# Graph attention: bias moved into the source rows by a matmul, ReLU folded into the scaling, GpSimd's two node operations removed

### What does this kernel compute?

```python
N, E, D, H, C = (1250, 12500, 768, 4, 192)          # 20000 edges are passed in, plus N self loops

def gat_conv(x, src, dst, W, a_src, a_dst, b):
    h = (x @ W).reshape(N, H, C)
    as_n = (h * a_src).sum(-1)
    ad_n = (h * a_dst).sum(-1)
    e = jax.nn.leaky_relu(as_n[src] + ad_n[dst], 0.2)
    m = jax.ops.segment_max(e, dst, num_segments=N)
    p = jnp.exp(e - m[dst])
    s = jax.ops.segment_sum(p, dst, num_segments=N)
    alpha = p / (s[dst] + 1e-16)
    out = jax.ops.segment_sum(alpha[:, :, None] * h[src], dst, num_segments=N)
    return out.reshape(N, H * C) + b
...
x1 = jax.nn.relu(x @ W_ah + b_ah)
xs = [jax.nn.relu(gat_conv(x1, src, dst, W, a_s, a_d, b)) for W, a_s, a_d, b in (...three layers...)]
node_emb = jnp.concatenate(xs, axis=1)
return jax.nn.relu(node_emb @ W_out + b_out)
```

### Which lines change?

The three biases are loaded in the lift block, on 33 partitions, and VectorE splits each into a rounded high part (partition 0) and a remainder (partition 32) in a tile of 64 partitions that is zero elsewhere. For each half of each tile of h one more matmul adds ones x bias parts to the accumulation; TensorE waits for the parts ahead of the 30 tiles. In the graph block the scaling on VectorE also takes the maximum with 0, GpSimd's two operations and its bias load go away, and SyncE's queue issues the stores.

```diff
@@ lift
+        BP = 64
+        bias_parts = sb("bias_parts", [BP, GL, D], F32R)
+        bias_raw = (ho[0:33, 0], ho[0:33, 1], junk[0:33, 0:D])
+        bias_ones = sb("bias_ones", [BP, T], F32R)
...
@@ lift, sync: after the loads of w, before those of arow
                 for i in range(GL):
+                    sp.dma_start(bias_raw[i], BIAS[i].partition_broadcast(33)).then_inc(bias_in, 16)
+                for i in range(GL):
...
@@ lift, gpsimd
+                e.memset(bias_parts[:].bitcast(F32), 0.0).then_inc(bias_zero, 1)
+                e.memset(bias_ones[:].bitcast(F32), 1.0).then_inc(bias_zero, 1)
...
@@ lift, tensor
                 e.wait_ge(mt_ok, NT)
+                e.wait_ge(bias_ok, GL)
...
                                     for x, y in ((xs, HIGH[l]), (xs, low), (xl, HIGH[l])):
-                                        ins = e.matmul(bank[0:T, c * 512:c * 512 + HALF], x[:, p, k], y[:, k, c * HALF:(c + 1) * HALF],
-                                                       start=(k == 0 and x is xs and y is HIGH[l]), stop=(k == KT - 1 and x is xl))
+                                        e.matmul(bank[0:T, c * 512:c * 512 + HALF], x[:, p, k], y[:, k, c * HALF:(c + 1) * HALF],
+                                                 start=(k == 0 and x is xs and y is HIGH[l]), stop=False)
+                                ins = e.matmul(bank[0:T, c * 512:c * 512 + HALF], bias_ones[:],
+                                               bias_parts[:, layer, c * HALF:(c + 1) * HALF], start=False, stop=True)
...
@@ lift, vector: ahead of its first other work
+                e.wait_ge(bias_in, 16 * GL)
+                e.wait_ge(bias_zero, 2)
+                for i, raw in enumerate(bias_raw):
+                    e.tensor_copy(bias_parts[0:1, i], raw[0:1]).then_inc(bias_hi, 1)
+                    e.tensor_copy(bias_parts[32:33, i], raw[32:33]).then_inc(bias_hi, 1)
+                e.wait_ge(bias_hi, 2 * GL)
+                for i, raw in enumerate(bias_raw):
+                    e.tensor_tensor(bias_parts[32:33, i], raw[32:33], bias_parts[32:33, i].bitcast(F32), ALU.subtract).then_inc(bias_ok, 1)
...
@@ graph, sync
-                for i, b in enumerate((g.gnn_b0, g.gnn_b1, g.gnn_b2)):
-                    sp.dma_start(bias[:, i * D:(i + 1) * D], b.partition_broadcast(T)).then_inc(b_in, 16)
...
+                def send(n, p):
+                    sp.wait_ge(sc_ok, n + 1)
+                    sp.dma_start(nodes[:, :, bass.ds(n, 1), :].rearrange("p t i c -> p t (i c)"), node[:, p]).then_inc(sent[p], 16)
+
                 with sp.Fori(0, GI // 2 - 1) as i:
                     for p in range(2):
...
                         fetch(i * 2 + p + 2, p)
+                        send(i * 2 + p, p)
...
@@ graph, gpsimd
-                        e.wait_ge(sc_ok, n + 1)
-                        e.tensor_tensor(node[:, p], node[:, p], bias[:, bass.ds(n * GC, GC)].unsqueeze(1).to_broadcast([T, NT, GC]),
-                                        ALU.add).then_inc(bi_ok, 1)
...
-                        e.tensor_scalar(node[:, p], node[:, p], 0.0, None, ALU.max).then_inc(node_ok, 1)
...
-                        e.dma_start(nodes[:, :, bass.ds(n, 1), :].rearrange("p t i c -> p t (i c)"), node[:, p]).then_inc(sent[p], 16)
...
@@ graph, vector
-                        ins = e.tensor_scalar(node[:, p, d], raw[:, d, 0:GC], rec[:, d:d + 1], None, ALU.mult)
+                        ins = e.tensor_scalar(node[:, p, d], raw[:, d, 0:GC], rec[:, d:d + 1], 0.0, ALU.mult, ALU.max)
```

More of the change, by code:

```diff
@@ L760, in lift @@
         ho = sb("ho", [T, 2, D])
+        BP = 64
+        bias_parts = sb("bias_parts", [BP, GL, D], F32R)
+        bias_raw = (ho[0:33, 0], ho[0:33, 1], junk[0:33, 0:D])
+        bias_ones = sb("bias_ones", [BP, T], F32R)
+        bias_in, bias_zero, bias_hi, bias_ok = sem("bias_in"), sem("bias_zero"), sem("bias_hi"), sem("bias_ok")
+        BIAS = (g.gnn_b0, g.gnn_b1, g.gnn_b2)
         A, B, C = ps("A", [128, 3 * 512]), ps("B", [128, 3 * 512]), ps("C", [128, 2, 512])
@@ L1025, in graph @@
         ring = sb("ring", [T, RING, N])
-        bias = sb("bias", [T, GI * GC])
         node = sb("node", [T, 2, NT, GC])
@@ L1032, in graph @@
         acc = ps("acc", [128, 5, 512])
-        cnt_in, b_in = [sem(f"cnt_in{q}") for q in range(NT // 2)], sem("b_in")
-        started = sem("started")
-        den_ok, rec_ok, sc_ok, bi_ok = sem("den_ok"), sem("rec_ok"), sem("sc_ok"), sem("bi_ok")
+        cnt_in = [sem(f"cnt_in{q}") for q in range(NT // 2)]
+        den_ok, rec_ok, sc_ok = sem("den_ok"), sem("rec_ok"), sem("sc_ok")
         uv_in = [sem("uv_in0"), sem("uv_in1")]
@@ L1039, in graph @@
         ones_ok, loop_ok = sem("ones_ok"), sem("loop_ok")
-        a_ok, t_ok, e_ok, p_ok, mm, acc_out, node_ok, dve = (
-            sem(n) for n in ("a_ok", "t_ok", "e_ok", "p_ok", "mm", "acc_out", "node_ok", "dve"))
+        a_ok, t_ok, e_ok, p_ok, mm, acc_out = (
+            sem(n) for n in ("a_ok", "t_ok", "e_ok", "p_ok", "mm", "acc_out"))
         with nc.Block() as block:
@@ L1054, in _ @@
                         "(t p n) o -> p t (n o)", p=T, n=N)).then_inc(cnt_in[q], 16)
-                for i, b in enumerate((g.gnn_b0, g.gnn_b1, g.gnn_b2)):
-                    sp.dma_start(bias[:, i * D:(i + 1) * D], b.partition_broadcast(T)).then_inc(b_in, 16)
                 fetch(1, 1)
+                nodes = g.node.rearrange("(t p) (i c) -> p t i c", p=T, c=GC)
+                def send(n, p):
+                    sp.wait_ge(sc_ok, n + 1)
+                    sp.dma_start(nodes[:, :, bass.ds(n, 1), :].rearrange("p t i c -> p t (i c)"), node[:, p]).then_inc(sent[p], 16)
                 with sp.Fori(0, GI // 2 - 1) as i:
@@ L1062, in _ @@
                         fetch(i * 2 + p + 2, p)
+                        send(i * 2 + p, p)
                 sp.dma_start(wo_raw[:].rearrange("p c k n -> p (c k) n"), weight_view(g.gnn_W_out)[:, 0:2 * KC]).then_inc(wo_in, 16)
+                for p in range(2):
+                    send(GI - 2 + p, p)
+                for s in sent:
+                    sp.wait_ge(s, 16 * GI // 2)
                 sp.wait_ge(wo_in, 16)
@@ L1069, in _ @@
                 e.memset(h[:, :, :, GC:HC], 1.0).then_inc(ones_ok, 1)
[L1070 to L1074, removed]
-                        e.wait_ge(sc_ok, n + 1)
-                        e.tensor_tensor(node[:, p], node[:, p], bias[:, bass.ds(n * GC, GC)].unsqueeze(1).to_broadcast([T, NT, GC]),
-                                        ALU.add).then_inc(bi_ok, 1)
-                        e.wait_ge(bi_ok, n + 1)
-                        e.sem_inc(started, 1)
-                        e.tensor_scalar(node[:, p], node[:, p], 0.0, None, ALU.max).then_inc(node_ok, 1)
-                        e.wait_ge(node_ok, n + 1)
-                        e.sem_inc(started, 1)
-                        e.dma_start(nodes[:, :, bass.ds(n, 1), :].rearrange("p t i c -> p t (i c)"), node[:, p]).then_inc(sent[p], 16)
-                for s in sent:
-                    e.wait_ge(s, 16 * GI // 2)
             @block.scalar
```

### What did one profiled run look like?

The page is one execution under the profiler, slowest core; times in us unless marked ns, Lnnn a source line. Parts: engine busy times, 40 slices in busy tenths (PEclk is TensorE's granted clock), DMA queues, the critical chain, the costliest instruction groups (busy, mean ns, idle before and its releaser), DMA issues. The chain is left out here.

```text
span 3424.7 us, 39817 instructions
## 1 busy us (share of the span) xinstructions
PE 2594.2 (76%) x14187; PEld 2234.6 (65%) x14187; DVE 1923.5 (56%) x3031; ACT 1116.7 (33%) x2133; POOL 843.7 (25%) x450
## 2 busy tenths in 40 slices
PE   2988888860086973688888479699969988899576
PEld 1757766760045973688888379644458988888576
DVE  4834444510075996588888432434357887778242
ACT  1124443400001110466666211111135765567121
POOL 2334444434401641033333300010021022210001
PEclk9999999985597986899999799899989999999798
DMA  3021111120042322322222233320010000000302
GB/s 138 10 49 10 10 14 5 7 41 1 1 153 84 115 73 76 122 72 73 72 72 91 71 115 106 119 79 14 18 39 2 17 17 17 17 0 1 118 20 62
DMA packets 177664, 181.26 MB, mean 53 GB/s; under 512 B 80215, under 2 KB 142797, under 8 KB 176942
## 3 DMA queue, kind: packets, MB, share of 16 engines
q1 hardware_dynamic: 83969, 141.04, 12.4%
q0 software_dynamic: 77664, 25.19, 4.5%
q10 hardware_dynamic: 15934, 13.88, 1.3%
HBM read 130.79 MB, written 48.81 MB: 52 GB/s over the span
## 5 line engine op out<-in xcount | busy, mean ns | idle before, releaser
L1195 PE MATMUL gr_acc<-gr_h,gr_ring 125*125 125x193 f32 x2400 | 436.4, 346 | 142.8 <-DVE gr_ring L1158 136.4
L1195 PEld LDWEIGHTS gr_acc<-gr_h,gr_ring 125*125 125x125 f32 x2400 | 424.7, 201 | 154.6 <-DVE gr_ring L1158 104.7
L351 POOL DMA_INDIRECT edge_table<-edge_add,edge_cell x160 | 324.1, 2025 | 440.3 <-DMA edge_table<-edge_add,edge_cell 407.3
L1130 DVE SCALAR_TENSOR_TENSOR gr_ring<-gr_vb,as,gr_ring 125x1250 f32<-125x1250 f32 x120 | 225.7, 1882 | 66.9 <-ACT gr_ring L1096 66.9
L1969 ACT ACTIVATE at_A<-at_S,at_nmax 125x416 f32<-125x416 f32 x360 | 213.8, 611 | 66.6 <-DVE at_nmax L2008 66.6
L2015 DVE TENSOR_TENSOR at_pl<-at_S,at_ph 125x375 fp32r<-125x375 f32 x360 | 190.2, 582 | 62.0 <-ACT at_ph L1962 61.9
L984 DVE CUSTOM_DVE_ANT_0 li_junk<-li_cnt,li_maskT 125x1250 f32<-125x1250 f32 x120 | 219.6, 1830 | 9.0 <-DMA li_cnt<-score_rows 5.2
L1693 PE MATMUL ro_PR<-ro_basis,ro_stage 128*125 128x512 f32 x480 | 213.5, 596 | 0.0
L1158 DVE SCALAR_TENSOR_TENSOR gr_ring<-gr_ring,gr_cnt 125x1250 f32<-125x1250 f32 x120 | 210.8, 1757 | 0.0
L844 PE MATMUL li_A<-xnT,li_wa 128*128 128x512 f32 (+1 forms) x108 | 40.3, 532 | 212.9 <-DMA li_wa<-in_L_gnn_W_ah_dram 212.9
L1096 ACT ACTIVATE gr_ring<-gr_ub,asad 125x1250 f32<-125x1250 f32 x120 | 160.7, 1340 | 108.9 <-PE gr_acc L1195 78.8
(11 more groups left out here) (383 smaller groups left out, 6058.3 us busy)
## 6 DMA issues: line engine op xcount, KB each, us to landing
gnn_h<-li_ho ACTq DMA_DIRECT2D x30, 375.0 KB
gr_h<-gnn_h SPq DMA_DIRECT2D x12, 937.5 KB
gnn_nodes<-gr_node POOLq DMA_DIRECT2D x12, 937.5 KB, 13.5
jo_node<-gnn_nodes SPq DMA_DIRECT2D x30, 375.0 KB
li_cnt<-score_rows SPq DMA_DIRECT2D x12, 610.4 KB
gr_ub<-score_uv SPq DMA_DIRECT2D x12, 610.4 KB
gr_vb<-score_uv SPq DMA_DIRECT2D x12, 610.4 KB
li_w<-in_L_gnn_W_dram SPq DMA_DIRECT2D x3, 2304.0 KB, 11.7
```

What stands on the lines that cost most here:

```text
L351: e.indirect_dma_start(out=g.table, out_offset=bass.IndirectOffsetOnAxis(ap=g.edge_cell[:, b:b + 1].bitcast(U32), axis=0), in_=g.edge_add[ ...
L1130: e.scalar_tensor_tensor(out=ring[:, j % RING], in0=vb[:, j // NT], scalar=g.as02[:, j % NT, bass.ds(i * 2 + j // NT, 1)], in1=ring[:, j % ...
L1195: ins = e.matmul(acc[0:T, d // 2, d % 2 * 256:d % 2 * 256 + HC], ring[:, j % RING, tile(d)], h[:, p, s], start=(s == 0 and d % 2 == 0), st ...
```

### What were the times without the change?

| what | us |
|---|---|
| time, median of 3 runs | 3432.76 |
| profiled execution: span of its trace (no separate time is listed for it) | 3424.7 |
| VectorE busy over the span | 1923.5 |
| TensorE matmul busy over the span | 2594.2 |
| GpSimd busy over the span | 843.7 |
| L1195, matmuls of the graph block, 2400 of them, busy | 436.4 |
| L1130 and L1158, VectorE in the graph block, 120 each, busy | 225.7 and 210.8 |
| scaling of the first head starts (L1143) | 1452.8 |
| scaling of the sixth head starts (L1143) | 1670.5 |
| last scaling starts / last store of node rows is issued (L1083) | 1920.9 / 1933.8 |

### What did the forecast say?

The prediction took TensorE to set the graph block's pace between heads' ends, running dry when GpSimd's work slows VectorE. It summed 88 + 10 - 8 = 90 us of gain to a forecast of 3343 us, range 3320 to 3375.

### Did it help?

Change in run time: -3.3%.

The kernel after takes 3320.07 us (median of 4 runs, 3315.17 to 3325.73) against 3433.37 us on the same chip: a ratio of 0.9673, 95% interval 0.9659 to 0.9688, or 113 us less. The profiled execution took 3325.73 us with a span of 3324.2.

A forecast was written before the change was run, and what follows sets the result against it.

The forecast's parts named there:

- That GpSimd stretches VectorE: Graph block: beside GpSimd's 12.9 us of bias add and ReLU, two VectorE instructions take 5.51 and 4.78 us.
- The rival it named: Graph block: loads that stay stretch VectorE, heads keep 43.5 us, time about 3443 us; chance of slower 0.02.
- Heads two to twelve each suffer once, so 11 times about 8 us: Graph block: removing GpSimd's work takes about 8 us from each of 11 heads, 88 us in all.
- the stretch, 7.3 us: Graph block: two VectorE instructions beside GpSimd's work take 7.3 us more than their usual 1.52 and 1.45.
- the 346 ns of the mean matmul: Graph block: TensorE runs dry, so its matmuls average 346 ns where 3.27 us for ten is 327.
- At the block's end ... another 10 us: End of graph block: add and ReLU stood between last scaling and its store; removing them saves 10 us.
- The price in lift: Lift: nine VectorE bias instructions ahead of the scores' work cost about 8 us with their waits.
- Sixty matmuls, at most 0.35 us each, make 21 us ..., less than the 25.5 us that TensorE waits: Lift: the added matmuls, 21 us, are hidden in TensorE's 25.5 us wait for VectorE at the block's end.

The follow-up runs named there:

- three other kernels: The kernel after with GpSimd's add and maximum on its own tiles (3409.78 us), with GpSimd only writing (3310.80 us), or with the bias load put back (3318.08 us).

### Why was the prediction right in direction and range, and where its terms were off?

The main cause is shown: GpSimd's bias add and ReLU read SBUF while VectorE ran its two-input instructions, and these had to wait. Two VectorE instructions per head were stretched from about 1.5 us to 5.51 and 4.78 us, TensorE ran dry, and a head took 43.5 us instead of 34.2. With the same two operations put back on tiles that nobody else uses, the kernel took 3409.8 us, on a chip where the kernel before takes 3426.2, and its heads 43.4 us; with the two operations alone taken from the kernel before, it fell from 3426.25 to 3314.75 us. With GpSimd at work for 10.2 us per head in the same place, but only writing, heads stayed at 34.2 us.

The prediction forecast 3343 us, in a range of 3320 to 3375; 3320.07 came, inside the range by 0.07 us, which is luck. It summed 88 us from the heads, 10 us at the block's end and a price of 8 us in the lift block, 90 in all; the timed gain is 113 us.

- That GpSimd stretches VectorE, and that this and not something else between the heads is what the change removes: right, as above. The rival it named, that something which stays does the stretching, is ruled out by the first two of these runs.
- "Heads two to twelve each suffer once, so 11 times about 8 us": right in mechanism, the size was off. In the traces ten heads became shorter by 9.35 us each on average and the last gap between two heads' ends by 8.4 us, 101.9 us. The prediction priced the stretch, 7.3 us, plus a little. It took the 346 ns of the mean matmul for a sign that TensorE waits, but that is a mean of busy time, which holds no waiting (332 ns after the change); part of it was the clock, which the prediction did not price. After its 6.60 us without work TensorE was granted 0.53 of its clock for six microseconds, and the same 202 instructions of a head were busy for 36.29 us instead of 33.21. The wait and those 3.1 us make up the 9.7 us of that head.
- "At the block's end ... another 10 us": the two operations gave 10.0 us (28.8 to 18.7 us from the last division to the next block's read, with them alone taken away). The store's move from GpSimd's to SyncE's queue gave another 4.5 (14.3), which the prediction left out.
- Left out altogether: the bias load that leaves the graph block. It sat 19.5 us long in SyncE's queue ahead of the second head's loads, for which ScalarE waited 15.4 us; now it waits 6.3 us, and the division at the end of the first head comes 100.2 us after the block's first load instead of 109.4. With the load put back alone it came at 110.1 us. That is 9 to 10 us more.
- The price in lift: 8 us forecast. Without the bias work lift took 397.5 us; with it 405.9 to 406.2 in three other kernels and 409.9 in the trace of the kernel after. VectorE's first product of the scores starts 8.5 us later in that trace, 7.2 in the other three. The nine bias instructions themselves took 6.2 us there; the rest of the delay is the wait for their loads.
- "Sixty matmuls, at most 0.35 us each, make 21 us ..., less than the 25.5 us that TensorE waits": hidden they are, as TensorE still waits 19.0 us for VectorE at the end of lift, but not for that reason. They took 436 ns each, 26.2 us in all, more than the wait set against them. What took up most of them is a second wait that the prediction did not look at: amid the tiles of h TensorE had waited 24.6 us for the low parts of the weights, and now waits 1.7.

In the graph block the terms are 101.9 + 14.5 + 9.2 = 125.6 us, which is the whole of what the block lost (606.3 to 480.8 us). Less the 8.5 to 9 us that lift costs in three traces, that makes 117, at the upper end of the interval of the timed gain (107 to 117 us); less the 12.6 us of lift in the trace of the kernel after, it makes 113. Which of the two is the usual price stays open. The trace of the kernel after is only 100.5 us shorter than that of the kernel before since in that execution lift began 11.8 us later, ahead of any changed instruction, and lift itself took 12.6 us more.

### What carries over to other kernels?

Where an engine's instruction takes several times its usual length, look at what GpSimd does in those very microseconds: work moved to an "idle" GpSimd is not free if it reads SBUF beside VectorE instructions with two inputs. Here 12.9 us of such work made a head 9.35 us longer, while 10.2 us of memsets cost nothing. Price a stall by what it does to the engine that sets the pace: the wait, and what the pace-setter's clock takes after it. And when a tile goes away, its load goes too: see what stood behind that load in the queue.

### What was not expected of the hardware?

GpSimd's maximum with a constant, one input of 125x1920, took 5.03 us with VectorE idle, longer than its add of two inputs of that size, 4.22 us. The size of the clock's share was not expected either: a wait of 6.6 us cost 3.1 us more afterwards.
